# Attention and expert layers of two images as one software pipeline over four passes (layer, image)

## The diff under test

The two blocks of both layers become one block. It goes through four passes: layer 2 of image 0 and image 1, then layer 3 of image 0 and image 1. The experts of a pass are cut into 17 steps, put into the same list WORK at fixed offsets from the pass's end, so that the experts of pass p stand between the score tiles of pass p + 1; the last pass's stand behind everything. Experts are done for one image at a time, in eight lanes (two halves of 16 tiles). One PSUM bank is set aside for their small products, and seven are handed round. The maxima are planned 7 units ahead of the scores. The normalised values of passes 2 and 3 are made in three parts as soon as the experts two passes earlier have added their result. VectorE takes over part of the statistics. The ScalarE table for gelu is loaded, and the one for exp loaded back, in each pass. The store goes out by halves of an image.

```diff
--- before.py
+++ after.py
-LANE_TILES = 7
+LANE_TILES = 4
+TOPK = 8
+R = LANES * E_
...
-def causal_attention(nc, m, k, w, front, values_made, tag, sem, to_clear):
+def attention_and_experts(nc, m, k, weights, experts, front, out):
...
+    LAYERS = 2
+    PASSES = NB * LAYERS
...
-    RING, RE = 8, 21
-    LEAD, LAG, BATCH = 30, 6, 12
+    LAST_PASS = PASSES - 1
+    RING, RE = 7, 21
+    LAG, BATCH = 6, 12
+    AHEAD, APART, CLOSE = 7, 0.85, 0.6
...
+    def ffn_base(p):
+        return (p + 1) * PER + 8
+    FFN = {"xt0": 1, "xt1": 6, "lg": 10, "top": 12, "merge": 17, "kept": 21, "gate_exp": 24, "pick": 25, "total": 28,
+           "wt": 31, "pool": 34, "mean": 38, "hidden": 42, "second": 46, "back": 50, "out0": 53, "out1": 55}
+    def values_at(p):
+        if p == 1:
+            return 1
+        return ffn_base(p - NB) + FFN["out0"] + 5 - (p - 1) * PER
+    VALUES_TO_MAX = 10
+    MAX_TIMES = []
+    for p in range(PASSES):
+        for j in range(NJ):
+            n = len(max_banks(j)) + 1
+            a = score_at(p, j - 1) if j else p * PER - 6
+            b = score_at(p, j)
+            MAX_TIMES += [a - AHEAD + (b - a) * i / n for i in range(n)]
+    for n in reversed(range(NM - 1)):
+        MAX_TIMES[n] = min(MAX_TIMES[n], MAX_TIMES[n + 1] - APART)
+    for n in range(NB * MAX_PER, NM):
+        p = n // MAX_PER
+        known = (p - 1) * PER + values_at(p) + VALUES_TO_MAX
+        MAX_TIMES[n] = max(MAX_TIMES[n], known, MAX_TIMES[n - 1] + CLOSE)
...
-    def max_time(n):
-        return n * NS / NM - LEAD
...
+    VALUES = {1: [(0, 12), (12, NT)]} | {p: [(0, 8), (8, HALF_TILES), (HALF_TILES, NT)] for p in range(NB, PASSES)}
...
+                at = min((p - 1) * PER + values_at(p) + 4 + 3 * f, max_time(max_at(p, f)) - 5)
+            timed += [(at, ("vT", p, f)), (at + (4 if p < NB else 2), ("q", p, f))]
...
+            if p < NB:
+                for part, x in enumerate((0, 6)):
+                    timed += [(at - 29, ("res", p, part)), (at - 11, ("rs", p, part)), (at - 9 + x, ("vr", p, part))]
+            else:
+                for part, (res, vr) in enumerate(((-3, 1), (0, 4), (2, 7))):
+                    timed += [(at + res, ("res", p, part)), (at + res + 1, ("rs", p, part)), (at + vr, ("vr", p, part))]
+        last = (p + 1) * PER
+        timed += [(last - 14, ("out", p, 0, DONE)), (last - 4, ("ors", p, 0, DONE)), (last - 3, ("xn", p, 0, DONE))]
+        timed += [(last + 9, ("out", p, DONE, NT)), (last + 10, ("ors", p, DONE, NT)), (last + 12, ("xn", p, DONE, NT))]
+        timed += [(ffn_base(p) + at, ("ffn", p, step)) for step, at in FFN.items()]
...
+    BY_DVE = {x for x in WORK if x[0] in ("out", "xn") and x[2] or x[0] == "res" and x[1] >= NB or
+              x[0] == "vr" and x[1] >= NB and not x[2]}
...
+        RB = [pb(f"r{i}", [P, QB]) for i in range(RING)]
+        SM = pb("sm", [P, 512])
...
+                for b in range(NB):
+                    p = PASSES - NB + b
+                    sp.wait_ge(out_added, 2 * p + 1)
+                    sp.dma_start(out[b, 0:HALF_TILES * P, :].rearrange("(t p) c -> p t c", p=P),
+                                 m.T[:, b, 0:HALF_TILES, :]).then_inc(m.stored, 16)
+                    sp.wait_ge(out_added, 2 * p + 2)
+                    sp.dma_start(out[b, HALF_TILES * P:LT * P, :].rearrange("(t p) c -> p t c", p=P),
+                                 m.T[:, b, HALF_TILES:LT, :]).then_inc(m.stored, 16)
+                    sp.dma_start(out[b, LT * P:S, :], m.T[0:LAST, b, LT, :]).then_inc(m.stored, 16)
+                sp.wait_ge(m.stored, 48 * NB)
...
+                def expert_step(x):
+                    _, p, what = x
+                    f = experts[layer(p)]
+                    if what in ("xt0", "xt1"):
+                        h = int(what[-1])
+                        bank_free(x)
+                        pe.wait_ge(xn_first, p + 1)
+                        if h:
+                            pe.wait_ge(xn_rest, p + 1)
+                        for g in range(LANE_TILES):
+                            last = nc.tensor.transpose(bank_of(x)[:, g * P:(g + 1) * P], lanes_of(p, h, g), k.ident[:])
+                        last.then_inc(xt_full, 1)
...
+                    elif what == "pool":
+                        pe.wait_ge(wt_read, p + 1)
+                        pe.wait_ge(total_read, p + 1)
+                        for g in range(LANE_TILES):
+                            for h in range(2):
+                                last = nc.tensor.matmul(SM[h * R:(h + 1) * R, POOLED:POOLED + LANES * C],
+                                                        WT[:, g, h * R:(h + 1) * R], lanes_of(p, h, g),
+                                                        start=g == 0, stop=g == LANE_TILES - 1)
+                        last.then_inc(pooled, 1)
+                    elif what == "mean":
+                        pe.wait_ge(mean_ready, p + 1)
+                        nc.tensor.matmul(SM[0:C, MEANS:MEANS + E_], PL[:], k.of_expert[:],
+                                         start=True, stop=True).then_inc(turned, 1)
+                    elif what == "hidden":
+                        pe.wait_ge(pt_ready, p + 1)
+                        for e in range(E_):
+                            last = nc.tensor.matmul(SM[:, HIDDEN + e:HIDDEN + e + 1], f.W1[:, e, :], PT[:, e:e + 1],
+                                                    start=True, stop=True)
+                        last.then_inc(hidden, 1)
...
+                    elif what in ("out0", "out1"):
+                        h = int(what[-1])
+                        bank_free(x)
+                        pe.wait_ge(ok_ready, p + 1)
+                        for g in range(LANE_TILES):
+                            last = nc.tensor.matmul(bank_of(x)[:, g * P:(g + 1) * P], EX[h * R:(h + 1) * R, g * P:(g + 1) * P],
+                                                    OK[h * R:(h + 1) * R].rearrange("p l c -> p (l c)"), start=True, stop=True)
+                        last.then_inc(out_full, 1)
...
+                    if kind == "ffn":
+                        expert_step(x)
...
+                        nc.scalar.preload_act_table_set("gelu_and_others")
+                        act.wait_ge(hidden, p + 1)
+                        nc.scalar.activation(HT[:], SM[:, HIDDEN:HIDDEN + E_], ACT.Gelu).then_inc(gelu_done, 1)
+                        nc.scalar.preload_act_table_set("natural_log_exp_and_others")
...
+                        if p >= NB and not f:
+                            act.wait_ge(s_full, score_at(p - 1, 0))
+                            act.wait_ge(m_full, max_at(p - 1, 0))
...
+                    if what == "top":
+                        dve.wait_ge(lg_ready, 3 * p + 3)
+                        step(nc.vector.max(M8[:], LG[:]))
+                        nc.vector.tensor_tensor(CM[:], M8[:][:, None, :].to_broadcast([P, 2 * LANES, TOPK]),
...
+                    elif x in BY_DVE and kind == "out":
+                        _, p, a, b = x
+                        mean, xn = m.mean[:, image(p), a:b], XN[:, image(p), a:b]
+                        t = m.T[:, image(p), a:b]
+                        dve.wait_ge(t_added, FINAL[("final", p, TAIL)] + 1)
+                        if p >= NB:
+                            dve.wait_ge(pooled, p - NB + 1)
+                        step(nc.vector.tensor_reduce(mean, t, AX.X, ALU.add))
+                        step(nc.vector.scalar_tensor_tensor(out=xn, in0=mean[:, :, None].to_broadcast([P, b - a, C]),
+                                                            scalar=-1.0 / C, in1=t, op0=ALU.mult, op1=ALU.add))
+                        step(nc.vector.tensor_tensor(SQL[:], xn, xn, ALU.mult))
+                        if p:
+                            dve.wait_ge(log_ready, ROOT[("ors", p - 1, a, b)] + 1)
+                        nc.vector.tensor_reduce(VAR[:, 1, a:b], SQL[:], AX.X, ALU.add).then_inc(dve_var, 1)
...
+                    elif x in BY_DVE and kind == "res":
+                        p = x[1]
+                        a, b = part_tiles(x)
+                        mean, res, sq, t = MEAN[:, a:b], RES[:, a:b], SQR[:, a:b], m.T[:, image(p), a:b]
+                        dve.wait_ge(out_added, 2 * (p - NB) + (1 if b <= HALF_TILES else 2))
+                        if not x[2]:
+                            dve.wait_ge(vr_ready, LOW_PARTS[("vr", p - 1, len(VALUES[p - 1]) - 1)] + 1)
+                            dve.wait_ge(log_ready, ROOT[("rs", p - 1, len(VALUES[p - 1]) - 1)] + 1)
+                        step(nc.vector.tensor_reduce(mean, t, AX.X, ALU.add))
+                        step(nc.vector.scalar_tensor_tensor(out=res, in0=mean[:, :, None].to_broadcast([P, b - a, C]),
+                                                            scalar=-1.0 / C, in1=t, op0=ALU.mult, op1=ALU.add))
+                        step(nc.vector.tensor_tensor(sq, res, res, ALU.mult))
```

(59 more changed lines are left out.)

780 lines of the change are left out of this document (347 added, 433 removed).

## What the kernel has to compute

```python
t = t + L2_attn(_ln_t(t));  t = t + L2_ffn(_ln_t(t))
t = t + L3_attn(_ln_t(t));  t = t + L3_ffn(_ln_t(t))

def attn(x):
    scores = jnp.einsum('bqd,bkd->bqk', x @ W_Q, x @ W_K) / sqrt(32)
    probs = softmax(where(causal, scores, -inf))
    return jnp.einsum('bqk,bkd->bqd', probs, x @ W_V)

def ffn(x):                                  # E = 16 experts, H = 128, K = 8
    probs = softmax(x @ gate_w.T + gate_b, axis=1)            # over the tokens
    vals, idx = top_k(probs.transpose(0, 2, 1), 8)            # 8 tokens for each expert
    pooled = sum over the 8 of vals * x[idx]                  # one vector for each expert
    out = gelu([pooled, 1] @ weight1) @ weight2 (with bias)   # of each expert
    return scatter_add(out * vals at idx)
```

## The kernel as it stood

| | |
|---|---|
| time, median of 3 (lowest to highest) | 732.11 us (731.71 to 732.20) |
| profiled execution, span of the slowest core | 730.5 us |
| TensorE busy (matmul) | 568.0 us, 78% |
| VectorE busy | 502.1 us, 69% |
| ScalarE busy | 357.7 us, 49% |
| GpSimd busy | 168.8 us, 23% |

### Profiler output for the unedited kernel

The page is one execution under the profiler, slowest core; times in us unless marked ns, Lnnn a source line. Parts: engine busy times, 40 slices in busy tenths (PEclk is TensorE's granted clock), DMA queues, the critical chain, the costliest instruction groups (busy, mean ns, idle before and its releaser), DMA issues. The chain is left out here.

```text
span 730.5 us, 15095 instructions; the slowest of 8 cores (727.0 to 730.5 us)
## 1 busy us (share of the span) xinstructions
PE 568.0 (78%) x5826; PEld 430.1 (59%) x5826; DVE 502.1 (69%) x1229; ACT 357.7 (49%) x725; POOL 168.8 (23%) x287
## 2 busy tenths in 40 slices
PE   0506688879866687478999999957689999999766
PEld 0204356556553444255777877837567778877745
DVE  3695757777955687869877788341898887784431
ACT  3212557776733433024676566822226765567420
POOL 6490009000000101545110027100135110253000
PEclk9998789999975857558999999975569999999865
DMA  6000000000000000000000000000000000000003
GB/s 124 1 0 1 1 2 3 2 2 3 2 2 0 1 0 1 0 1 2 2 2 2 3 2 1 3 1 2 0 0 2 2 2 2 4 2 2 2 1 45
DMA packets 28632, 4.19 MB, mean 6 GB/s; under 512 B 28078, under 2 KB 28206, under 8 KB 28494
## 3 DMA queue, kind: packets, MB, share of 16 engines
q1 hardware_dynamic: 28560, 3.22, 3.5%
HBM read 2.26 MB, written 0.80 MB: 4 GB/s over the span
## 5 line engine op out<-in xcount | busy, mean ns | idle before, releaser
L868 DVE TENSOR_REDUCE attn_mx<-L3a_r 128x1 f32<-128x512 f32 (+4 forms) x168 | 94.3, 626 | 10.4 <-PE L3a_r L674 9.3
L868 DVE TENSOR_REDUCE attn_mx<-L2a_r 128x1 f32<-128x512 f32 (+4 forms) x168 | 94.3, 626 | 10.2 <-PE L2a_r L674 9.5
L782 ACT ACTIVATE L3a_e<-L3a_r 128x512 f32<-128x512 f32 (+3 forms) x168 | 82.0, 593 | 14.3 <-PE L3a_r L657 13.8
L782 ACT ACTIVATE L2a_e<-L2a_r 128x512 f32<-128x512 f32 (+3 forms) x168 | 82.0, 593 | 14.3 <-PE L2a_r L657 13.8
L674 PE MATMUL L3a_r<-L3a_vT,L3a_qT 128*128 128x512 f32 (+4 forms) x218 | 65.7, 398 | 5.8 <-DVE L3a_qT L899 3.8
L674 PE MATMUL L2a_r<-L2a_vT,L2a_qT 128*128 128x512 f32 (+4 forms) x218 | 65.8, 399 | 4.9 <-DVE L2a_qT L899 3.0
L1494 PE MATMUL win_mx<-win_mk,win_xw 113*64 113x196 f32 x256 | 27.9, 364 | 38.2 <-DVE win_mk L1693 21.6
L657 PE MATMUL L3a_r<-L3a_qT,L3a_vT 128*128 128x512 f32 (+2 forms) x218 | 54.6, 360 | 0.4 <-DVE attn_mx L868 0.3
L657 PE MATMUL L2a_r<-L2a_qT,L2a_vT 128*128 128x512 f32 (+2 forms) x218 | 54.6, 359 | 0.4 <-DVE attn_mx L868 0.3
L674 PEld LDWEIGHTS L3a_r<-L3a_vT,L3a_qT 128*128 128x128 f32 x218 | 40.0, 210 | 19.9 <-DVE attn_mx L868 6.9
L674 PEld LDWEIGHTS L2a_r<-L2a_vT,L2a_qT 128*128 128x128 f32 x218 | 40.2, 212 | 18.9 <-DVE attn_mx L868 6.7
(11 more groups left out here) (424 smaller groups left out, 1130.3 us busy)
## 6 DMA issues: line engine op xcount, KB each, us to landing
T<-in_x SPq DMA_DIRECT2D x2, 384.0 KB, 4.6
L2a_qT<-L2a_nm SPq DMA_DIRECT2D x48, 0.5 KB, 2.1
L3a_qT<-L3a_nm SPq DMA_DIRECT2D x48, 0.5 KB, 2.1
out<-T SPq DMA_DIRECT2D x2, 384.0 KB, 4.1
win_mq<-win_nmt SPq DMA_DIRECT2D x32, 3.1 KB, 1.7
L2f_wide<-in_L_wide SPq DMA_DIRECT2D x1, 288.5 KB
L3f_wide<-in_L_wide SPq DMA_DIRECT2D x1, 288.5 KB
L2f_narrow<-in_L_narrow SPq DMA_DIRECT2D x1, 266.1 KB
```

The costliest lines, as they stand in the source:

```text
L782: nc.scalar.activation(E[0:r, n % RE, 0:w], bank_of(x)[0:r, 0:w], ACT.Exp).then_inc(exp_done, 1)
L868: return nc.vector.tensor_reduce(to, frm, AX.X, ALU.max)
```

## Forecast, written ahead of the run

The prediction took TensorE to bound attention and a chain of small dependent steps the experts; -66.5 + 15 + 27 - 7 - 4 = -35 us, with -10 and +5 together -40 us, gave 692 us (674 to 710).

## Measured

New time over old: 1.0596, so slower.

The changed kernel takes 775.11 us (774.68 to 776.80) against 731.91 us: 43 us more, ratio 1.0596 with a 95% interval of 1.0581 to 1.0611. Its profiled execution spans 773.1 us on the slowest core.

The account below looks back on a forecast made before the run.

Parts of the forecast that it names:

- - 66.5: Exposed expert stretch and second layer's start, 36.7 + 29.8 us, were to be hidden under the next pass's scores.
- - 10: First layer's drain under second layer's work: most of one stretch's 7 us idle TensorE goes, -10 us with end gaps.
- the second start: Second layer's start: its matmuls, 23.8 us at clock 0.63, were to cost about 15 us at full clock.
- The hidden experts: Three per-image expert runs under the next pass's scores: 9 us of TensorE each at full clock, 27 us together.
- The last image's experts: Experts left exposed at the end: 8 instead of 14 transposes, 8 instead of 28 output matmuls, about 27 instead of 34 us.
- The first layer's start: First 21 us: maxima only 7 ahead of the scores rather than 30 were to give some 3 to 5 us.
- near 90% busy: VectorE, with expert work and part of the statistics: in-order waits with seven banks open gaps on TensorE, +5 us.
- The way to be slower: Twelve expert steps each block the in-order queues by 2 us, 72 us, giving about 769 us; chance of slower 0.05.

Follow-up runs that it names:

- run 7: Not a follow-up run: the words belong to "maxima that run 7 units ahead instead of 30", where "run" is a verb; no measured time belongs to it.

## Afterwards

### Why the prediction was wrong

The prediction was 692 us (674 to 710) and faster with a chance of 0.94; measured were 775.1 us, slower by 43.2.

**The main cause.** The pipeline puts two things among TensorE's attention matmuls that used to stand outside: the experts' products with one moving column, now once for every image, and the wait of the second layer for the expert results, twice. Both cost time of their own, and TensorE's clock falls to half around both, so that the attention tiles beside them take longer. With expert 0's weights used for all (no one-column products in passes 0 to 2) the changed kernel took 750.1 us, 25.0 less; 19.1 of that are the products' own time. With the second layer's statistics and values left out it took 754.1, 21.0 less; TensorE's idle time fell by 9.4 of it. With both it took 734.8, in a single run. So the two hold 40.3 us of the changed kernel's time. That is near the 43.2 us by which it is slower, but it is not an account of them: part of what was left out the kernel before does as well, and with both out the pipeline only comes back to the time before and gains nothing. The clock's share is less than half: the sum of TensorE's busy time times (1 - clock) rose from 29.2 to 49.1 us, so it explains at most 20 of the 44.0 us that the pipeline lost.

**What bounds the kernel.** The prediction took TensorE for the bound in attention at a clock of 0.99 and a chain for the bound of the experts at about 0.6. That was right for the kernel before. The step that failed was to price work moved under busy attention as if attention would keep its clock of 0.99, and as if an image's experts cost 9 us of TensorE. Measured was half clock for 91 of the 395 us from 340 to 735 us, and 15.2 us for an image's experts. Its sum for the part from 319.5 us to the last image's experts came to 338 us (371.5 - 66.5 + 15 + 27 - 4 - 10 + 5). Measured were 415.5. The 77.5 us between them are three terms:

- *The attention matmuls, 40 us.* About 300 us were forecast (312.8 less 8.8 for the second start at full clock, less 4 for the first), 340.2 measured. At most some 31 of these are the clock. The forecast left about 10 us of half-clock loss in the whole part (29.2 of before, less 8.8 for the second start, less about 10 in the exposed experts); measured were 49.1, of which I estimate 8 to lie in the expert steps, from the clock's records over their matmuls. Some 9 us are not the clock: at full clock too the score matmuls of 128x512 took longer, 436 ns on average from 342 to 415 us, where no expert stands among them, against 417 ns before (342 to 417 us); with seven banks in the kernel before it was 424 ns. Where the rest of the 9 us comes from, no run here shows.
- *Idle time of TensorE, 19 us.* Some 11 us were forecast (33.8, less 17.9 in the stretches that go, less 10, plus 5), 29.8 measured. At each of the two boundaries TensorE waits 2.9 us for ScalarE's copy of the first values, which stands behind the statistics' roots in ScalarE's order (and these wait 2.1 us for VectorE's variances), and 3.0 to 3.3 us for GpSimd, which first finishes 8.2 us of statistics of the previous pass's output. At the end of the last pass the same statistics stand ahead of a mask on GpSimd, and TensorE waits 4.9 us for it. With all values made by VectorE the time was 770.5, so GpSimd's place in the order costs 4.6 us at the boundaries.
- *The hidden experts, 18.6 us.* Forecast 9 us of TensorE for an image, 27 for three; measured 15.2 and 45.6. That is more than the 36.7 us of the exposed stretch that they replace. The prediction scaled 24.85 us by the clock of 0.60 and took three fifths of that for one image. The step with most of it doesn't halve with the images: 32 matmuls of one column took 5.2 us, and the same 32 with two columns, for two images at once, 4.9 and 5.2 us before, with the clock falling 2.0 to 2.3 us into the step in both kernels. With the second layer's products (1.9 us) that is 7.0 of the 15.2 us. Its time is that of loading weights: the loads are busy for 15.13 of the step's 15.38 us, and per-image experts load every weight twice as often.

The rows of the tile for small products show it (engine, tiles, count, then shortest, median and longest duration in ns); the first row is of the kernel before, the others of the kernel after:

```profile
L2133 PE MATMUL L2f_sm<-L2f_pT,L2f_narrow x32: 247/248/350, 501.4 to 506.0; 33*128 33x2 f32 x32
...
L766 PEld LDWEIGHTS attn_sm<-attn_ffn_pT,L2f_narrow x64: 183/188/334, 466.2 to 586.4; 33*128 33x128 f32 x64
L766 PE MATMUL attn_sm<-attn_ffn_pT,L2f_narrow x64: 247/247/350, 466.2 to 586.4; 33*128 33x1 f32 x64
...
L742 PEld LDWEIGHTS attn_sm<-attn_ffn_sum,same_expert x8: 189/190/333, 452.0 to 748.3; 128*128 128x128 f32 x8
```

Two moving columns (33x2) take 247 to 350 ns and one (33x1) the same. The Trainium skill, page "TensorE: Matmul & The Clock Gate", section "LDWEIGHTS (loading the stationary operand)", says that a weight load is priced by its columns and not by the rows it fills. The trace agrees: 128 columns take 183 ns at best with 33 rows filled (L766) and 189 ns with 128 (L742).

**The last image's experts.** 27 us were forecast instead of 34; the stretch took 36.0. TensorE's busy time fell as thought, 25.1 to 22.0 us, but its idle time rose from 8.9 to 14.0. It waits 2.5 us for VectorE's normalised last tiles ahead of the second transposes, and the chain of small steps is as long for one image as for two. The forecast had also counted the output matmuls wrongly, 8 instead of 28: 28 are the trace's records of 14 matmuls, and the 8 of one image leave 16 records, 3.06 us instead of 5.65. The 32 matmuls of the experts' first layer took 7.0 us here, all at half clock, where before part of them still ran at full clock (5.2 us).

**The first layer's start.** 3 to 5 us were forecast from maxima that run 7 units ahead instead of 30. The first score tile came 7.5 us earlier (332.8 against 340.3 us), but the first score tile behind pass 0 ended at nearly the same time (415.4 against 416.1), with fewer maxima done. The seventh bank's part is small: the kernel before with seven banks took 736.7 us, 5 more for four images. What holds pass 0 back besides stays open; two waits of 0.6 and 1.3 us for VectorE near 390 and 397 us, while VectorE is 58% busy from 380 to 400 us, point to the order of the list.

**VectorE.** It was to come near 90% busy and to open gaps. It was busy 256.1 of 395 us, 65%. That step was wrong; VectorE had room.

**The way to be slower.** The prediction gave it a chance of 0.05 and priced it at 769 us: twelve expert steps, each blocking the queues by 2 us. The time is near by luck; the mechanism is not what happened. No wait of half a microsecond or more stands ahead of an expert step of TensorE in passes 1 to 3; the steps were placed with enough room. The price was the clock, the weight loads and the boundary.

**On the clock.** It fell 2 us into a run of one-column matmuls although TensorE was busy for 5.50 of 5.50 us (466 to 471.5 us) in the profile. Leaving these products out kept it at 1.00 there; three pieces (778.6 us) or four pairs between tiles and a piece of eight experts (785.0 us) did not, though both brought a new wait of 0.5 to 0.9 us ahead of the first products. The kernel before shows the same fall, 2.0 us into the same step with two columns (711.9 us). The Trainium skill, page "TensorE: Matmul & The Clock Gate", section "Part 1: The HAM clock gate", says that the clock is set by how busy the engine has been of late. Busy time as the profile counts it does not bear that out here; the measurement decides. At the boundaries it fell behind waits of 2.9 to 3.3 us, which fits the sentence. Still open is the stretch of 13.65 us at half clock that stays at each boundary when both causes are out: ahead of it stand waits of 0.6 and 1.0 us and short matmuls only, which no run here separates.

### What to carry to other kernels

Work hidden under a busy TensorE costs its own time there, and on top of it what it does to the engine's clock and order: 32 weight loads for one moving column took 5.2 us, and the tiles behind them ran at half clock for some 10 us. Taking them out gave back 19.1 us of their own time and some 10 us of TensorE's time beside them, and two ways to spread them out made the kernel slower (778.6 and 785.0 us). Look in the trace of before at where the clock falls, and ask what will stand behind that step after the change: here the fall was already there, 2 us into these products. Before cutting a batch to make it hideable, count the weight loads that the cut repeats: here the experts' first layer is four runs of 32 matmuls instead of two, and the three hidden expert runs (45.6 us of TensorE) are dearer than the exposed stretch (36.7 us) that they replace. Where one layer's end feeds the next layer's start inside the pipeline, look at every engine's order at that point, GpSimd's and ScalarE's too; a wait of 3 us there was followed by up to 17 us at half rate.

### What the runs showed of the hardware

- Matmuls that keep TensorE busy without a gap can still be followed by half clock: 32 matmuls with one moving column, 5.2 us, and the granted clock went from 1.00 to 0.50 while they ran.
- Once fallen, the clock stayed down for 13.65 us with score tiles of 128x512 behind; in other places 3.4, 6.8, 10.2 and 17.1 us.
- One moving column costs as much as two when every matmul loads its own weights: 247 to 248 ns in the middle and 350 ns at most, with 33x1 in the changed kernel and with 33x2 before. One starts 0.112 us after the other at full clock and 0.213 us at half, in both kernels. So 32 of them took 5.2 us where the clock fell 2 us into them, and 7.0 us in the last pass, all at half clock.
- In all runs here the clock's records hold 1.00 and 0.50 only, on all eight cores.
